# Dividing by the scale on ScalarE in steps 4 to 6 of a weight quantiser

**Profiler page.** One profiled execution on the slowest core, in us unless ns is written; L12 is line 12 of the kernel. 1 busy time (PEld: TensorE's weight loads), 2 busy tenths in 40 slices (PEclk: granted clock), 3 DMA queues, 4 the chain that ended last, 5 costly groups with the idle time before them and its releaser, 6 DMA issues.

```text
span 323.0 us, 4544 instructions
## 1 busy us (share of the span) xinstructions
PE 295.7 (92%) x1402; PEld 246.1 (76%) x1402; DVE 260.2 (81%) x431; ACT 170.3 (53%) x273; POOL 107.4 (33%) x101
## 2 busy tenths in 40 slices
PE   1385998988999999979999999999999999999995
PEld 1274777777888788858878788888888888888884
DVE  5999999999999999999995966848839649468341
ACT  2898987997888894469042433223414432233100
POOL 0699999589599847600000000000000000000000
PEclk9999799999999999979999999999999999999999
DMA  6973210201114000050218173170360530711102
GB/s 183 363 248 120 68 33 0 68 5 61 32 36 153 10 2 0 0 175 22 65 52 255 20 214 111 48 258 18 100 224 0 201 124 0 284 41 65 67 32 98
DMA packets 13331, 31.17 MB, mean 96 GB/s; under 512 B 2307, under 2 KB 7683, under 8 KB 12291
## 3 DMA queue, kind: packets, MB, share of 16 engines
q1 hardware_dynamic: 13314, 30.98, 28.9%
HBM read 22.58 MB, written 8.39 MB: 96 GB/s over the span
## 4 chain that ended last, share of the span: by engine, by line
PE 50%; DVE 6%; DMA 2%; issue 1%; ACT 0%; ACTq 0%; DVEq 0%; SPq 0%
PE acc L1420 10%; PE acc L1419 10%; PE acc L1418 10%; PE q_ps L1418 4%; PE q_ps L1420 4%; PE q_ps L1419 4%; PE ps_u L1405 4%; PE acc L1424 2%; DMA x_raw<-xT 2%; DVE x_lo L1060 1%; DVE s_whole L1085 1%; DVE y L1164 0%; DVE s_whole L1079 0%; DVE s_whole L1069 0%; DVE t_raw L1176 0%
## 5 line engine op out<-in xcount | busy, mean ns | idle before, releaser
L971 DVE SCALAR_TENSOR_TENSOR q_ps<-mask,dcb,q_ps 128x512 f32<-128x512 uint8 x96 | 72.0, 750 | 1.7 <-ACT mask L638 0.7
L638 ACT ACTIVATE mask<-norm,negbrk 128x512 uint8<-128x512 f32 x96 | 61.6, 714 | 4.8 <-POOL norm L516 3.8
L1305 PE MATMUL acc<-w_hi,weff_lo 128*128 128x512 f32 x128 | 33.1, 393 | 1.5 <-POOL weff_lo L525 1.5
L1297 PE MATMUL acc<-w_hi,weff_hi 128*128 128x512 f32 x96 | 30.0, 394 | 1.4 <-ACT weff_hi L647 1.4
L1297 PE MATMUL acc<-w_lo,weff_hi 128*128 128x512 f32 x96 | 29.7, 390 | 0.0
L525 POOL TENSOR_TENSOR weff_lo<-quan,weff_hi 128x256 fp32r<-128x256 f32 x32 | 23.9, 769 | 15.1 <-ACT weff_hi L647 15.1
L1305 PEld LDWEIGHTS acc<-w_hi,weff_lo 128*128 128x128 f32 x128 | 23.2, 188 | 6.3 <-POOL weff_lo L525 1.9
L777 ACT ACTIVATE s_hi<-s_whole 128x512 fp32r<-128x512 f32 x8 | 5.1, 632 | 41.8 <-DVE s_whole L1079 41.8
L773 ACT ACTIVATE s_hi<-s_whole 128x1024 fp32r<-128x1024 f32 x8 | 8.5, 1062 | 35.0 <-DVE s_whole L1072 35.0
L1418 PE MATMUL acc<-t_hi,s_hi 128*128 128x512 f32 x64 | 25.0, 390 | 0.1
L1419 PE MATMUL acc<-t_lo,s_hi 128*128 128x512 f32 x64 | 24.9, 389 | 0.0
(11 more groups left out here) (169 smaller groups left out, 799.9 us busy)
## 6 DMA issues: line engine op xcount, KB each, us to landing
x_raw<-xT SPq DMA_DIRECT2D x8, 1024.0 KB, 5.4
y_out<-y SPq DMA_DIRECT2D x14, 512.0 KB, 2.8
stage<-w SPq DMA_DIRECT2D x8, 512.0 KB, 5.9
b_raw<-lora_b SPq DMA_DIRECT2D x64, 64.0 KB, 2.2
wraw<-weight SPq DMA_DIRECT2D x14, 256.0 KB, 3.0
y_out<-y SPq DMA_DIRECT2D x4, 256.0 KB, 2.0
stage<-weight SPq DMA_DIRECT2D x2, 256.0 KB, 6.5
stage<-lora_a SPq DMA_DIRECT2D x8, 64.0 KB, 3.2
```

Of the source, the lines that this page charges most:

```text
L638: a.activation(mask[:, k % 2, i, :], norm[:, k % NN, :], ACT.Sign, bias=negbrk[:, i + 1:i + 2]).then_inc(mask_ready, 1)
L971: v.scalar_tensor_tensor(out=bank, in0=mask[:, k % 2, n - 1, :], scalar=dcb[:, n:n + 1], in1=bank, op0=ALU.mult, op1=ALU.add).then_inc(sel ...
L1297: t_.matmul(acc[2 * i + h][:], weff_hi[:, k % 3, t, i * P:(i + 1) * P], w[:, j * OP + t, h * HB:(h + 1) * HB], start=j == 0 and n == 0 and ...
L1305: last = t_.matmul(acc[2 * i + h][:], weff_lo[:, k % 3, t, i * P:(i + 1) * P], w_hi[:, j * OP + t, h * HB:(h + 1) * HB], start=False, stop ...
```

**Old kernel.**

| | before |
|---|---|
| time, median of 3 runs | 324.89 us (324.18 to 325.34) |
| profiled execution: its time, its span | 325.0 us, 323.0 us |
| PE busy | 295.7 us (92%) |
| VectorE (DVE) busy | 260.2 us (81%) |
| ScalarE (ACT) busy | 170.3 us (53%) |
| GpSimd (POOL) busy | 107.4 us (33%) |
| GpSimd's normalise, 128 x 512 | 15 times, 1047 ns each |
| granted TensorE clock, mean | 0.989 |

**Task.**

```python
lora_delta = lora_B @ lora_A * (LORA_ALPHA / LORA_RANK)
scale = jnp.exp(scale_log)
wg = (weight + lora_delta).reshape(O, I // GROUP, GROUP)
normalized = wg / scale
idx = jnp.searchsorted(thresholds, normalized, side='left')
quantized = cb[idx]
w = quantized - normalized + normalized
w_eff = (w * scale).reshape(O, I) + lora_delta
x = x + x @ w_eff.T
x = x + einsum(x, W) + einsum(einsum(x, A), Bm) * SCALING
```

**Modification.** In steps 4, 5 and 6 `normalise` goes from GpSimd to ScalarE. There it takes four operations a step, one for each 128 x 128 block, with the block's column of `rscale` as the scale of an in-place Copy; GpSimd's one operation a step is left out, so that it goes from one split to the next. On ScalarE the four operations stand ahead of the step's first mask, behind `copy_delta(6)`, `copy_delta(7)` and `copy_delta(8)`. In step 5 the rounding `high_weff(3)` comes after two masks where it came after four. Those who wait for `norm` of these steps wait on a semaphore of ScalarE.

```diff
+        norm_ready_a = sem("norm_ready_a")
...
+        NORM_BY_A = (4, 5, 6)
...
         def norm_wait(eng, k):
+            by_a = sum(1 for a in NORM_BY_A if a <= k)
             if k == 0:
                 eng.wait_ge(norm_ready_v, 1)
+            elif k in NORM_BY_A:
+                eng.wait_ge(norm_ready_a, OP * QI * by_a)
             else:
-                eng.wait_ge(norm_ready_g, k)
+                eng.wait_ge(norm_ready_g, k - by_a)
...
             low(W[2])
             low(W[3])
             low_weff(1)
-            normalise(4)
             diag(6)
             diag(7)
             low(W[4])
             low(W[5])
             low_weff(2)
-            normalise(5)
             low(W[6])
             low(W[7])
             low_weff(3)
-            normalise(6)
             add_eye(5)
...
+            def normalise(k):
+                wsum_wait(act, k)
+                j, q = k % NJ, k // NJ
+                for t in range(OP):
+                    for g in range(QI):
+                        c = (j * OP + t) * G + q * QI + g
+                        n = norm[:, k % NN, block_of(t, g)]
+                        a.activation(n, n, ACT.Copy, scale=rscale[:, c:c + 1]).then_inc(norm_ready_a, 1)
...
             copy_delta(6)
+            normalise(4)
             masks(4, range(0, 2))
             high_weff(2)
             masks(4, range(2, NM))
             for piece in (W[6], W[7]):
                 high(piece)
             copy_delta(7)
-            masks(5, range(0, 4))
+            normalise(5)
+            masks(5, range(0, 2))
             high_weff(3)
+            masks(5, range(2, 4))
             masks(5, range(4, NM))
             copy_delta(8)
+            normalise(6)
             masks(6, range(0, 2))
```

**Forecast.** The prediction took VectorE to set the pace where the change acts. With its work unchanged (0 us) and no new wait, the terms summed to 0 us, so 324.9 us was forecast, between 324.1 and 325.8.

**Effect.** Change in run time: -0.22%.

The kernel takes 324.12 us (median of 22 runs, 323.63 to 325.13) where the kernel before takes 324.90 us (22 runs, 324.10 to 325.75). The ratio is 0.9978 with a 95% interval of 0.9970 to 0.9987: 0.4 to 1.0 us faster. The profiled execution took 323.63 us, its span is 321.8 us, and the mean granted clock 0.993.

What follows compares the result with a forecast made beforehand.

Steps and rivals of the forecast that it cites:

- VectorE's steps: From 34.5 us on VectorE sets the pace; its work was to stay unchanged with no new wait, 0 us.
- The four divisions: On ScalarE in a step: four operations on 128 x 128 blocks at 0.2 to 0.35 us each, 0.8 to 1.4 us.
- step 4's norm: In step 4, the tightest: norm ready at 39.8 to 40.4 us, before VectorE's first count at 40.66 us.
- GpSimd's two pairs of splits of W: In steps 5 and 6: GpSimd's splits, like the rounding of step 3, were to come about 1 us earlier.
- only to wait later: In steps 5 and 6: TensorE gains nothing from splits and rounding about 1 us earlier, as VectorE still delivers at the same time.
- the sum became 0: Whole kernel: VectorE's work unchanged and no new wait, together 0 us; no change, chance 0.87.

**Why the prediction was wrong.**

The prediction was no change, 324.9 us; the kernel takes 324.12, 0.22% less (0.13 to 0.30%). The time lies in the range that was given, but at its edge, and the gain is real.

**The main cause.** After step 15, when the weight is done and the product with the tokens is prepared, VectorE starts to add blocks of x, operations with both inputs in SBUF, while GpSimd still works off its last sum and remainders. What the change moved is the end of that sum. The two do not run side by side there: VectorE's first addition ends 0.54 to 0.56 us after GpSimd's sum, whenever the sum ends. Before the change VectorE came 0.68 us before the sum's end and the addition took 1.23 us; after it, VectorE came 0.21 us before and the addition took 0.75 us. The 0.48 us lie on the chain that starts the first product, since TensorE waits about 2 us for VectorE there. In six kernels with the same order of operations there, the addition's time adds up in the same way, from the time to the end of GpSimd's sum and some 0.55 us behind it:

| kernel | sum ends after VectorE comes, us | VectorE's addition, us | ratio of time to before |
|---|---|---|---|
| before | 128.59 - 127.91 = 0.68 | 1.23 | 1 |
| changed | 127.85 - 127.64 = 0.21 | 0.75 | 0.9978 (0.9970 to 0.9987) |
| the rounding of step 3 earlier, all divisions on GpSimd | 128.48 - 127.80 = 0.68 | 1.24 | 0.9998 (0.9987 to 1.0010) |
| only step 6's division on ScalarE | 128.04 - 127.65 = 0.39 | 0.94 | 0.9998 (0.9978 to 1.0019) |
| both of these, nothing more | 127.51 - 127.33 = 0.18 | 0.74 | 0.9976 (0.9952 to 1.0001) |
| changed, with 0.68 us more of GpSimd's work ahead of the sum | 128.41 - 127.55 = 0.86 | 1.42 | 0.9998 (0.9984 to 1.0013) |

The last row takes the cause back: all of the change stays, only GpSimd's sum is as late as before or later, and no gain shows. Its median of 325.03 us stands on one chip beside 324.15 us of the fifth row. From the other side, with GpSimd's sum left out of the kernel before (a copy on ScalarE stands in, and the subtraction is not computed) the addition took 0.70 us and the ratio was 0.9985 (0.9973 to 0.9996). With the sum done twice in the changed kernel the time rose to 326.59 us.

The Trainium skill, "SBUF — State Buffer", section "SBUF: two separate sides", says that VectorE and GpSimd share one pair of SBUF ports, over which a VectorE operation with two SBUF inputs and a GpSimd operation that reads SBUF exclude each other: whichever starts first holds it for its whole instruction, and the other is fully blocked. The trace agrees but for a little: the addition ends a fixed 0.55 us after the sum, where it takes 0.68 us undisturbed (the third of the groups shown below), so some 0.13 us of it passes beside the sum. VectorE's operations in the steps take at most one tile from SBUF, the rest from PSUM, and there GpSimd's work cost them nothing that shows: from 34 to 55 us GpSimd was busy without a break in the profile before, and its 78 mask additions from 34.5 us on all took 741 to 764 ns.

**What held.** VectorE's steps did not get faster or slower: its operations in the steps keep their distance, 0.23 to 0.27 us earlier throughout, 0.23 of which is the landing of its first input. The four divisions took 1.27 us (0.8 to 1.4 was given), step 4's norm was there at 38.59 + 1.27 = 39.86 us, or 40.1 us by the clock of the kernel before (39.8 to 40.4 was given; 38.94 us with 0.8 and 1.4 added gives 39.7 and 40.3), and no count of VectorE waited for it. GpSimd's two pairs of splits of W came 1.0 and 1.7 us earlier against VectorE and the rounding of step 3 0.47 us earlier, where about 1 us was given.

**The step that failed** is that TensorE could use the earlier work of GpSimd and ScalarE "only to wait later", since VectorE delivers each step at the same time; with it the sum became 0, where 0.52 us was gained up to the first product. Two things were wrong in it. First, not all of the lead was lost in a wait of TensorE. For the rounding of step 3 the step held: moved ahead alone, it ended TensorE's 0.86 us wait at step 3, and the wait at step 5 took the lead back (62.47 us from VectorE's first operation, 62.49 before). But in step 6 the masks started 0.25 us earlier against VectorE (54.45 - 3.43 = 51.02 before, 53.97 - 3.20 = 50.77 after), step 5's rounding reached TensorE 0.30 us earlier, and GpSimd's remainders of step 7 0.64 us earlier. From there TensorE ran without a wait to the end of the steps, so the lead stayed in its stream (0.64 us again at step 13), and it ended the 0.44 us that GpSimd had stood still for TensorE's step 13 ahead of its last sum.
```profile
L1085 DVE TENSOR_TENSOR s_whole<-x_raw,s_whole 128x512 f32<-128x512 f32 x2 | 3.6, 1795 | 0.0
...
L1069 DVE TENSOR_TENSOR s_whole<-x_raw 128x512 f32<-128x512 f32 x2 | 1.9, 958 | 0.1
...
L1079 DVE TENSOR_TENSOR s_whole<-x_raw 128x512 f32<-128x512 f32 x1 | 0.7, 682 | 0.0
```

Three groups of one shape, with 0.0 to 0.1 us of idle time ahead of them, and means of 1795, 958 and 682 ns: what lies over 682 ns is, by the same reading, time in which GpSimd held them up.

**Which part of the change counts.** The earlier rounding alone left step 6's masks waiting for GpSimd's division (2.23 us). With step 6's division alone on ScalarE, ScalarE ran into TensorE's step 3, which the late rounding had put off (0.96 us). Both together, with the divisions of steps 4 and 5 left on GpSimd, gave an addition of 0.74 us and 324.15 us. So by the trace those two divisions are not needed.

**What stays open.** The addition explains 0.48 us, the medians differ by 0.78, and the interval of the difference reaches from 0.4 to 1.0 us, so a second, smaller part can be neither shown nor ruled out. TensorE's granted clock at the start of the product differs between the two profiles, a mean of 0.76 from 139 to 146 us before and 1.00 after, and the one shown before took 0.51 us longer from the first product on. But the clock does not tell the kernels with the gain from those without. With the rounding of step 3 earlier and nothing else the clock was 1.00, and no gain showed. In the changed kernel with GpSimd's sum put off again the clock was 0.76, and from the first product to the start of VectorE's last operation it took 178.43 us, no more than the five profiles at 1.00 (178.29 to 178.49 us; the two others at 0.76 took 178.80 and 178.78). Much of what TensorE loses at the lower clock it would have waited anyway: in the five profiles at 1.00 it waits 0.97 to 0.98 us for VectorE later in the product, as here in the changed kernel, and in the three at 0.76 its timeline shows no wait at that place:

```profile
166.81 0.47 PE L1435 MATMUL acc<-t_hi,s_hi 128*128 128x512 f32 x1 [0.98 <-DVE y L1175]
```

Executions with the same mean granted clock over their whole span, 0.995, show the difference as well. On one chip their mean time is 324.80 us before (14 executions) and 324.31 with the sum left out (8); on another it is 325.08 before (9), 324.86 for the changed kernel with the sum put off again (6), and 324.04 with step 6's division and the earlier rounding (5).

How the lead arose is open in part. Of the 0.64 us at step 7, 0.30 came through ScalarE, while the rest arose at GpSimd: it began step 5's remainders 0.92 us after ScalarE's rounding had begun in the kernel before and 0.56 us after it in the changed one. With step 6's division alone on ScalarE the rounding came no earlier than before (61.75 us from VectorE's first operation, 61.71 before), and the whole lead of 0.32 us was this later part. The 0.92 us end just behind the second of the two roundings of the step, the 0.56 us already behind the first. Why was not found.

**To carry to other kernels.**

An engine with no idle time can still be waiting: compare the durations of operations of one shape across the span before calling it the pace-maker, above all VectorE's operations with two SBUF inputs beside GpSimd's. When work goes off an engine that nobody waits for, follow its lead along the streams to the next place where engines meet; a stream that runs on a backlog carries a lead unchanged over many steps. And a gain that small is tested best by putting the one suspected delay back into the faster kernel.

**What the runs showed of the hardware.**

- VectorE and GpSimd take turns in both directions where VectorE reads two tiles from SBUF: GpSimd's pair of remainders of step 15 took 2.34 us beside VectorE's additions, and 1.44 us elsewhere in the steps.
- In the eight profiles of the kernels here, the granted clock from 139 to 146 us was 0.76 as a mean (with some 3 us at 0.50, which is 1.2 GHz) where TensorE had waited 1.93, 2.75 and 4.06 us ahead of the first product, and 1.00 where it had waited 1.35, 1.90, 1.91, 2.06 and 2.23 us. What decides near 2 us was not seen. It cost 0.5 us at most here: from the first product to the start of VectorE's last operation it took 178.43, 178.78 and 178.80 us in the three profiles at 0.76, and 178.29 to 178.49 us in the five at 1.00.
- GpSimd began step 5's remainders 0.91 to 0.92 us after ScalarE's rounding had begun in the three kernels with all divisions on GpSimd, and 0.56 to 0.57 us after it in the five with step 6's division on ScalarE.
